# The null key's values go through the output weights once; the sign moves into the centring and the rounded input's copy ahead of the gate's scale

**Profile.** The page is one execution under the profiler, slowest core; times in us unless marked ns, Lnnn a source line. Parts: engine busy times, 40 slices in busy tenths (PEclk is TensorE's granted clock), DMA queues, the critical chain, the costliest instruction groups (busy, mean ns, idle before and its releaser), DMA issues.

```text
span 77.1 us, 1612 instructions; the slowest of 8 cores (76.1 to 77.1 us)
## 1 busy us (share of the span) xinstructions
PE 68.8 (89%) x464; PEld 56.0 (73%) x465; DVE 47.7 (62%) x128; ACT 34.0 (44%) x86; POOL 22.3 (29%) x40
## 2 busy tenths in 40 slices
PE   1999999969849599999999999999999999986960
PEld 0332863658748379989989899999897969965940
DVE  2431238764799969959589799598400175746850
ACT  1500292550593992956939839915111036014010
POOL 4360019029610100100101005502988800531000
PEclk9999999999999999999999999999999999999999
DMA  0899999992000000000000000000000000000000
GB/s 0 223 170 276 310 293 354 307 321 81 0 13 0 4 0 0 0 0 0 0 8 0 0 0 0 0 0 0 8 8 0 0 0 8 0 0 0 0 0 15
DMA packets 1804, 4.63 MB, mean 60 GB/s; under 512 B 220, under 2 KB 516, under 8 KB 1796
## 3 DMA queue, kind: packets, MB, share of 16 engines
q1 hardware_dynamic: 1652, 4.26, 18.9%
q10 hardware_dynamic: 144, 0.27, 1.5%
HBM read 4.50 MB, written 0.03 MB: 59 GB/s over the span
## 4 chain that ended last, share of the span: by engine, by line
PE 75%; DVE 12%; issue 8%; POOL 1%; DVEq 0%; ACT 0%; POOLq 0%; ACTq 0%
PE probsT L803 9%; PE probsT L883 9%; PE scores L768 7%; PE scores L770 6%; PE scores L769 6%; PE attn L768 5%; PE attn L770 5%; PE attn L769 5%; PE attn L879 4%; PE scores L782 4%; PE scores L871 3%; PE probsT L895 2%; DVE part_max L550 2%; PE attn L911 2%; DVE pT_lo L573 2%
## 5 line engine op out<-in xcount | busy, mean ns | idle before, releaser
L432 ACT CAST pT_hi<-probsT 128x512 fp32r<-128x512 f32 x21 | 11.8, 594 | 13.4 <-PE probsT L803 13.4
L550 DVE TENSOR_REDUCE part_max<-scores 128x1 f32<-128x512 f32 (+1 forms) x21 | 13.9, 678 | 5.7 <-PE scores L794 4.7
L441 ACT ACTIVATE probs<-scores,neg_max 128x512 f32<-128x512 f32 (+1 forms) x21 | 14.1, 691 | 2.3 <-DVE neg_max L555 2.3
L573 DVE TENSOR_TENSOR pT_lo<-probsT,pT_hi 128x512 fp32r<-128x512 f32 x21 | 13.7, 683 | 0.2
L803 PE MATMUL probsT<-ident,probs 128*128 128x128 f32 x84 | 11.3, 273 | 0.9 <-DVE pT_lo L573 0.9
L803 PEld LDWEIGHTS probsT<-ident,probs 128*128 128x128 f32 x84 | 9.8, 141 | 1.8 <-issue 1.1
L351 POOL TENSOR_SCALAR inv_rows<-ones,inv_sum 128x128 f32<-128x128 f32 x7 | 2.6, 371 | 25.1 <-DVE inv_sum L566 25.1
L768 PE MATMUL scores<-ctxT_hi,qk_hi 128*128 128x512 f32 (+1 forms) x18 | 8.0, 444 | 1.3 <-ACT probs L441 1.2
L883 PE MATMUL probsT<-dense 128*128 128x512 bf16 x20 | 7.6, 535 | 1.7 <-DVE dense L631 1.6
L879 PE MATMUL attn<-ones 128*128 128x128 f32 x64 | 7.9, 280 | 0.0
L768 PE MATMUL attn<-pT_hi,ctx_hi 128*128 128x256 f32 (+1 forms) x24 | 7.9, 330 | 0.0
(11 more groups left out here) (137 smaller groups left out, 114.8 us busy)
## 6 DMA issues: line engine op xcount, KB each, us to landing
ctx<-in_ctx SPq DMA_DIRECT2D x1, 768.0 KB, 9.5
ffn<-in_ffn SPq DMA_DIRECT2D x1, 768.0 KB, 12.1
wk<-in_wk SPq DMA_DIRECT2D x2, 256.0 KB, 5.2
ctxT<-in_ctxT SPq DMA_DIRECT2D x2, 256.0 KB, 5.5
wv<-in_wv SPq DMA_DIRECT2D x1, 512.0 KB
wo<-in_wo SPq DMA_DIRECT2D x1, 512.0 KB
wq<-in_wq ACTq DMA_DIRECT2D x1, 260.0 KB, 3.4
wq<-in_wq SPq DMA_DIRECT2D x1, 256.0 KB, 6.8
```

Source lines behind the costliest of these rows:

```text
L432: nc.scalar.copy(pT_hi[:, c, rows_of(t)], probsT[:, c, :]).then_inc(pT_hi_ready, 1)
L441: nc.scalar.activation(probs[:, t % PROBS, c0:c1], scores[:, k, 0:c1 - c0], ACT.Exp, bias=neg_max[:, t:t + 1], accum_out=part_sum[:, t, k: ...
L550: dve.tensor_reduce(part_max[:, t, k:k + 1], scores[:, k, 0:c1 - c0], AX.X, ALU.max).then_inc(maxima_found, 1)
L573: dve.tensor_tensor(pT_lo[:, c, rows_of(t)], probsT[:, c, :], pT_hi[:, c, rows_of(t)].bitcast(F32), ALU.subtract).then_inc(pT_lo_ready, 1)
```

**Timings so far.**

| what | value |
|---|---|
| time, median of 3 | 78.87 us (78.63 to 79.05) |
| time of the profiled execution | 78.65 us |
| its span (slowest core, core 2) | 77.1 us |
| busy: PE, DVE, ACT, POOL | 68.8 (89%), 47.7 (62%), 34.0 (44%), 22.3 us (29%) |
| chain that ended last | PE 75%, DVE 12%, issue 8% |
| products `scores<-null_row,null_value` (L857) | 12, from 54.4 to 62.1 us |
| PE's waits in the loop over tiles | 1.2 us before tile 2's scores (until 22.21), 0.9 us before transposes (until 26.53) |
| GpSimd: last `ctx_lo` done | 20.54 us |
| `out` store, wait for its landing | 1.1 us |
| granted TensorE clock | 1.00 on all cores |

**Computes.**

```python
# x: (8, 56, 128), ctx: (8, 1500, 128), 16 heads of 64, one extra null key/value
def stable_layernorm(x, g):
    x = x / max(x, axis=-1)                    # divides by a signed maximum
    return (x - mean(x)) * rsqrt(var(x) + 1e-5) * g
def xattn(x, context):
    x = stable_layernorm(x, g_in)
    q = x @ Wq;  k, v = split(context @ Wkv)
    k = concat([null_kv[0], k]);  v = concat([null_kv[1], v])   # for every head
    attn = softmax(q * 64 ** -0.5 @ k.T)
    return stable_layernorm(heads_joined(attn @ v) @ Wo, g_out)
def ffn(x):                                    # int8 activations, ternary weights
    return bitlinear(silu(bitlinear(x, w_gate)) * bitlinear(x, w_up), w_down)
x = x + xattn(layernorm(x), ctx)
x = x + ffn(layernorm(x))
```

**Patch.** The null key's probabilities are no longer taken from the transposed tiles. VectorE multiplies column 0 of each tile's probabilities by the inverse sum (128x1, 7 times); ScalarE's queue writes the 128x7 result into a scratch tensor in HBM and reads it back as 16 heads x 56 queries. The null value, spread by heads over a 128x8x16 tensor, goes through the output weights in 8 products beside tiles 1 and 2 (`null_output`), and one product of 16 heads adds it to the output ahead of the last `project`. The 12 products in `values_of`, GpSimd's six steps and the load of the null value are gone. In the tail, z is centred and multiplied by the sign in one instruction, the mean is signed beside it, and the residual takes GpSimd's root as it is; `yqT` is copied ahead of `gate_scale`.

```diff
-                pool.tensor_tensor(rstd[0:N, :], var_eps[0:N, :], minus_half[0:N, :], ALU.pow).then_inc(root_done, 1)
+                pool.tensor_tensor(root_out[0:N, :], var_eps[0:N, :], minus_half[0:N, :], ALU.pow).then_inc(root_done, 1)
             def repeat_inverses(t):
                 pool.wait_ge(inv_ready, t + 1)
                 pool.tensor_scalar(inv_rows[:, t, :], ones[:], inv_sum[:, t:t + 1], 1.0, ALU.mult, ALU.mult
                                    ).then_inc(inv_rows_ready, 1)
-
-            def null_probabilities(g):
-
-                cols = group_cols(g)
-
-                pool.wait_ge(pT_lo_ready, BANKS * GROUPS[g][1])
-                pool.wait_ge(spread_copied, g + 1)
-                pool.tensor_tensor(null_sum[0:1, cols], pT_hi[0:1, 0, cols].bitcast(F32),
-                                   pT_lo[0:1, 0, cols].bitcast(F32), ALU.add).then_inc(null_sum_ready, 1)
-                pool.wait_ge(null_sum_ready, g + 1)
-                pool.tensor_tensor(null_row[0:1, cols], null_sum[0:1, cols], spread[0:1, 0:cols.stop - cols.start],
-                                   ALU.mult).then_inc(null_row_ready, 1)
...
+            pool.wait_ge(heads_cleared, 1)
+            for e in range(2):
+                pool.affine_select(null_heads[half[e]], null_heads[half[e]], pattern=[[2, PAIRS], [-1, H]],
+                                   compare_op=ALU.not_equal, fill=1.0, base=e, channel_multiplier=0
+                                   ).then_inc(heads_marked, 1)
             pool.wait_ge(constants_set, 2)
-            root()
+            root(rstd)
             pool.wait_ge(x_averaged, 1)
             pool.tensor_scalar(xc[0:N, :], xin[0:N, :], x_moments[0:N, 0:1], 1.0, ALU.subtract, ALU.mult
                                ).then_inc(xc_ready, 1)
@@ -402,22 +404,23 @@
             low_ctxT(2)
             for k in range(BANKS):
                 low_ctx(k)
+            pool.wait_ge(wq_loaded[0], 16)
+            pool.wait_ge(heads_marked, 2)
+            pool.tensor_scalar(null_heads[:], null_heads[:], null_value, 1.0, ALU.mult, ALU.mult
+                               ).then_inc(heads_ready, 1)
             for t in range(TILES):
                 repeat_inverses(t)
-                if t == TILES - 2:
-                    null_probabilities(0)
-            null_probabilities(1)
             round_weights(0)
-            null_probabilities(2)
             round_weights(1)
             round_weights(2)
-            root()
+            root(out_rstd)
             pool.wait_ge(x_averaged, 1)
             pool.wait_ge(signed_ready, 1)
-            pool.tensor_scalar(x2_mean[0:N, :], z_mean[0:N, :], signed_rstd[0:N, :], x_moments[0:N, 0:1],
+            pool.wait_ge(root_done, 2)
+            pool.tensor_scalar(x2_mean[0:N, :], signed_mean[0:N, :], out_rstd[0:N, :], x_moments[0:N, 0:1],
                                ALU.mult, ALU.add).then_inc(x2_mean_ready, 1)
-            root()
+            root(rstd)
             pool.wait_ge(x2_mean_ready, 1)
             pool.wait_ge(x2c_ready, 1)
             pool.tensor_scalar(x2[0:N, :], x2c[0:N, :], x2_mean[0:N, :], 1.0, ALU.add, ALU.mult).then_inc(x2_ready, 1)
...
                 if t >= PROBS:
                     act.wait_ge(probsT_ready, BANKS * (t - PROBS + 1))
+
+                    act.wait_ge(null_found, t - PROBS + 1)
                 act.wait_ge(neg_max_ready, t + 1)
                 for k in range(BANKS):
                     c0, c1 = bank_cols(k)
...
+            def copy_null_out():
+                act.wait_ge(null_out_filled, 1)
+                nc.scalar.copy(null_out[0:H, :], side[0:H, 0:D]).then_inc(null_out_ready, 1)
+
             def copy_spread(g):
                 cols = group_cols(g)
...
                     act.wait_ge(attn_drained, g)
-                    act.wait_ge(null_row_ready, g)
                 nc.scalar.copy(spread[:, 0:width], side[:, 0:width]).then_inc(spread_copied, 1)
             act.dma_start(wq0[:], a["wq0"]).then_inc(wq_loaded[0], 16)
@@ -498,12 +506,20 @@
                 exps(t)
                 if t > 0:
                     high_part(t - 1, LATE)
+                if t == 3:
+                    copy_null_out()
                 if t == 4:
                     copy_spread(0)
+
+            act.wait_ge(null_found, TILES)
+            act.dma_start(scratch.rearrange("(t p) -> p t", p=P), null_rows[:], allow_slow_non_contiguous=True
+                          ).then_inc(null_written, 16)
             high_part(TILES - 1, EARLY)
             high_part(TILES - 1, LATE)
             copy_spread(1)
             copy_values(0)
+            act.wait_ge(null_written, 16)
+            act.dma_start(null_probs[0:H, :], scratch.rearrange("(h q) -> h q", q=N)).then_inc(null_loaded, 16)
             copy_spread(2)
             copy_values(1)
             copy_values(2)
...
+
+            def null_row(t):
+                dve.wait_ge(inv_ready, t + 1)
+                dve.tensor_tensor(null_rows[:, t:t + 1], probs[:, t % PROBS, 0:1], inv_sum[:, t:t + 1], ALU.mult
+                                  ).then_inc(null_found, 1)
             def low_part(t, banks):
...
                 low_part(t - 1, EARLY)
+                null_row(t - 1)
             sum_rows(TILES - 1)
             invert_sums(TILES - 1)
             low_part(TILES - 2, LATE)
+            null_row(TILES - 1)
             low_part(TILES - 1, EARLY)
             for k in range(3):
                 sum_weights(k)
...
             chain([dve.tensor_scalar(z_mean[0:N, :], z_sum[0:N, :], 1.0 / D, None, ALU.mult)])
-            chain([dve.tensor_scalar(z[0:N, :], z[0:N, :], z_mean[0:N, :], None, ALU.subtract)])
             done(signed)
+            centred = step(dve.tensor_scalar(z[0:N, :], z[0:N, :], z_mean[0:N, :], sign[0:N, :],
+                                             ALU.subtract, ALU.mult))
+            dve.tensor_tensor(signed_mean[0:N, :], z_mean[0:N, :], sign[0:N, :], ALU.mult).then_inc(signed_ready, 1)
+            dve.wait_ge(xc_ready, 1)
+            done(centred)
             dve.wait_ge(root_done, 2)
-            dve.tensor_scalar(signed_rstd[0:N, :], rstd[0:N, :], sign[0:N, :], None, ALU.mult).then_inc(signed_ready, 1)
-            dve.wait_ge(xc_ready, 1)
-            dve.wait_ge(signed_ready, 1)
-            dve.scalar_tensor_tensor(x2c[0:N, :], z[0:N, :], signed_rstd[0:N, :], xc[0:N, :], ALU.mult, ALU.add
+            dve.scalar_tensor_tensor(x2c[0:N, :], z[0:N, :], out_rstd[0:N, :], xc[0:N, :], ALU.mult, ALU.add
                                      ).then_inc(x2c_ready, 1)
             dve.wait_ge(x2c_ready, 1)
@@ -723,11 +747,11 @@
             dve.wait_ge(squares_summed, 1)
             dve.tensor_scalar(var_eps[0:N, :], square_sum[0:N, :], 1.0 / D, EPS, ALU.mult, ALU.add).then_inc(root_asked, 1)
+            dve.wait_ge(yT_filled, 1)
+            dve.tensor_scalar(yqT[:], side[:, 0:N], ROUND, None, ALU.subtract).then_inc(yT_ready, 1)
             dve.wait_ge(root_done, 3)
             dve.tensor_scalar(gate_scale[0:N, :], step_in[0:N, :], rstd[0:N, :], wmean[0:N, 0:1],
                               ALU.mult, ALU.mult).then_inc(gate_scale_ready, 1)
-            dve.wait_ge(yT_filled, 1)
-            dve.tensor_scalar(yqT[:], side[:, 0:N], ROUND, None, ALU.subtract).then_inc(yT_ready, 1)
             dve.wait_ge(gate_scale_ready, 1)
             chain([dve.tensor_tensor(hidden_scale[0:N, :], gate_scale[0:N, :], up_ratio[0:N, :], ALU.mult)])
             chain([dve.reciprocal(eps_hidden[0:N, :], hidden_scale[0:N, :])])
...
                     pe.wait_ge(spread_copied, g)
+                else:
+                    pe.wait_ge(null_out_ready, 1)
                 if g > 1:
...
                 if g == 0:
-                    pe.wait_ge(value_weights_loaded, 3 * 16)
+                    pe.wait_ge(value_weights_loaded, 2 * 16)
                 else:
                     pe.wait_ge(values_ready, g)
-                h0, h1 = READY[g], READY[g + 1]
-
-                pe.wait_ge(null_row_ready, g + 1)
-                pairs = [((h0 + 1 - e) // 2, (h1 + 1 - e) // 2) for e in range(2)]
-                for e, (p0, p1) in enumerate(pairs):
-                    nulls = null_row[:].rearrange("a (p e n) -> a e p n", e=2, n=N)[:, e, p0:p1, :]
-                    nc.tensor.matmul(values_bank[half[e], p0:p1, :], null_value[:], nulls, start=True, stop=False)
-
                 pe.wait_ge(attn_drained, g + 1)
-                for e, (p0, p1) in enumerate(pairs):
-                    for p in range(p0, p1):
-                        h = 2 * p + e
-                        last = nc.tensor.matmul(values_bank[half[e], p, :], wv[:, h, :],
-                                                attnT[:, h * N:(h + 1) * N], start=False, stop=(p == p1 - 1))
+                for h in range(READY[g], READY[g + 1]):
+                    last = nc.tensor.matmul(values_bank[half[h % 2], h // 2, :], wv[:, h, :],
```

(62 more changed lines are left out.)

**After the run.** Slower: a run takes 13.2% more time than it did.

The changed kernel takes 89.4 us (median of 4 runs, 88.36 to 89.61) against 78.8 us: a ratio of 1.1316, with a 95% interval of 1.1222 to 1.1409. The profiled execution, the shortest of the four, took 88.36 us against 78.65; both it and its span are 9.7 us longer. Some executions of every kernel show a lower granted clock on a few cores and take longer for it; the ratios here leave them out.

The account below looks back on a forecast made before the run. TensorE was taken as full from 27 us to the last projection, with the chain of short steps setting the end behind it. Middle 0.35 us plus tail 0.75 us made 1.1 us: 78.87 to 77.8 us, range 76.9 to 78.6.

Parts of the forecast that it names:

- the landing time: Store of the null rows, ahead of ScalarE's second spread copy: up to 8 us from the issue counted as free.
- the bad case: 896 stores of 4 bytes land late and hold ScalarE: 81 us for a 13 us store; slower in any way 0.07.
- Products of the null value beside tiles 1 and 2 cost nothing: 8 products with the output weights, about 0.9 us twice, fall into TensorE's waits of 1.2 and 0.9 us: counted 0.
- The 12 null products were worth 1.15 us on the chain: Removing the 12 null products saves 0.34, 0.5 and 0.3 us on the chain, together 1.15 us.
- The one product in their place costs 0.2 us: The one product that replaces the 12 null products is two instructions, 0.2 us.
- ScalarE's wait for the last null row takes back 0.6 us: ScalarE waits to issue the store; high parts start near 50.7 us, weight sums slip to about 54.4: about 0.6 us lost.
- the middle: Null products gone, less their replacement and ScalarE's wait for the last null row: 0.35 us net gain.
- The tail gives 0.75 us: Residual 0.3 us sooner without the separate signed root; rounded input copied ahead of gate_scale, gate products about 0.45 us forward.

**Why the prediction was wrong.**

It forecast 77.8 us, in the range 76.9 to 78.6, and the kernel took 89.4. **The main cause is the store of the null row.** 896 numbers of 4 bytes each are written close together into HBM, and this store lands 9.2 to 17.9 us after its issue. With the store alone laid out anew, as 128 runs of 28 bytes (the numbers read back then stand in another order), it landed in 1.4 to 2.8 us and the kernel took 78.25 us: some 11 us are the store's.

The prediction named this danger (a late store holds ScalarE ahead of the second copy of the spread sums, free up to 8 us, 81 us for a landing after 13) and gave 0.07 to all ways to end slower. **The step that failed is the landing time**, which its sum took as free: 17.7 us on the slowest core, where it counted on no more than 8. It was given no row of its own: the only store in the trace was the output's, 28 KB in long rows with a wait of 1.1 us, and nothing there resembled 896 stores of 4 bytes. The path of the damage was as described. ScalarE waited 12.5 us for the landing at 67.9 us, VectorE for ScalarE's copy, TensorE for VectorE, and the last scaling started 7.5 us late.

The price of the bad case was too low. Its two figures do not go together (5 us beyond the free 8 would make 82.8 us and not 81; some 10 us were free, as on the core whose store landed after 9.2 us the last scaling was not late), and two costs were left out. One is the clock. TensorE had been without work since about 62 us, and the granted clock fell from 1.00 to 0.50 (from 2.4 to 1.2 GHz) at about 66 us. The products up to the first reading of the output took 1.8 us more than before the change, and the tail, filled with products at half the clock, 10.92 us where the same tail took 10.16 with the store in runs of 28 bytes. The other is the reading back, which took 3.0 to 4.8 us in place of 2.0 to 2.5. On the core whose store landed after 13.8 us TensorE waited for these rows until 68.5 us, and that core's span was 83.7 us, against 75.9 with the store in runs of 28 bytes. So moving ScalarE's wait elsewhere would hardly have saved the kernel: on the slowest core the rows were there at 71.2 us and TensorE used them at 71.5 (argued from the trace, not run).

What makes such a store late was settled as far as this, with one run of each kernel but eight cores in each; in these kernels the rows read back come from x, so the null key's probabilities are left out. It is not the DMA engines' work on small runs: the same 896 runs into SBUF landed in 2.2 us, with as much of the engines' time. It does not grow with their number: 384 of them landed in 8.6 to 16.4 us. It is not the size of 4 bytes: 64 bytes apart, all 896 landed in 2.3 to 4.6 us, and 16 bytes apart in 3.2 to 5.3 us. What is left is the crowding of many small writes in the same few bytes of HBM. Whether it is the same 64 bytes that count, or a small region as such, stays open, since the spacing changed both; 128 runs of 28 bytes filled the same 3.5 KB quickly, which speaks for the number of writes to one place. Open too are whether the writes must come from different DMA engines, and whether one core storing alone would be as late as eight at once.

In the Trainium skill, the section "Specifications" of "DMA: Bandwidth & Descriptors" has the DMA engines read, modify and write below 512 bytes; runs of 28 bytes that landed in 1.4 to 2.8 us show that this alone is no long delay. Its section "Anatomy of one DMA — SWDGE (gpsimd) path", which is on transfers issued by GpSimd, puts most of a fixed cost of about 2 us into the receipt of the last write, and quotes that this can be "a surprisingly long delay especially when the write target is HBM". This store was issued from ScalarE's queue; its trace has the same order of things, with the packets over by 52 us and the landing at 67.9, but a delay far above 2 us.

The smaller steps, read from the kernel whose store goes out in runs of 28 bytes and, for the tail, from the kernel before with the tail's edits alone:

- *Products of the null value beside tiles 1 and 2 cost nothing.* Nearly: they took 1.0 us each, and the scores of tile 3 started 0.1 us later than before.
- *The 12 null products were worth 1.15 us on the chain.* A little more: 0.34, 0.64 and 0.33 us. The middle figure is the stretch from the spread transposes to the first projections, 6.15 us before and 5.51 after.
- *The one product in their place costs 0.2 us.* It took 0.35 us on the chain.
- *ScalarE's wait for the last null row takes back 0.6 us.* Right in mechanism, too small. The high parts began at 50.7 us, as forecast, the weight sums were done 1.3 us later, and TensorE reached the spread transposes at 55.69 in place of 55.16, although 0.34 us of products ahead of them were gone: 0.87 us, of which 0.1 us was there since the tiles before. The reason is that VectorE takes the mean of the weight sums only behind the last low part, and TensorE waits for that too.
- So the middle came out at 1.31 - 0.35 - 0.87, about 0.1 us (the last six projections start at 63.34 in place of 63.42), where the forecast was 0.35 us.
- *The tail gives 0.75 us.* The tail's edits alone gave 0.55 us (0.37 to 0.73). The silu did come 0.74 us sooner, but the product behind it only 0.46 us: it now stood behind the three small steps that turn `gate_scale` into the rounding's floor. They end at 70.24 us, as `gate_scale` itself came only 0.25 us sooner (69.22 in place of 69.47). Then TensorE, whose filling products used to end last, waited for VectorE. The term was taken from one branch, and the other was not followed to where they meet.

Without the late store the kernel takes 78.25 us and not 77.8: the forecast gain was right in sign and twice too large. Nearly all of what is gained is the tail's, as the tail's edits alone make 78.3 us; moving the null key brought nothing that these runs can tell from zero.

**What to carry to other kernels.**

A round trip through HBM to turn a column into rows can fail on the layout of its writes: 896 packed runs of 4 bytes landed after 9.2 to 17.9 us, the same bytes as 128 runs of 28 after 1.4 to 2.8. Let each partition write its numbers as one run and let the read put them in order (such a read was not run here), and look at the landing time of the very pattern before anything waits on it. If a step that an in-order engine waits for has no row in the trace, its time is not a detail of the bad case but the widest term of the sum, and the range should say so. Where a wait leaves TensorE without products, as from 62 to 69.5 us here, count the products behind it at half the clock as well.

**What the runs showed of the hardware.**

- A store of 3.5 KB landed in 1.4 to 2.8 us (128 runs of 28 bytes into HBM), in 2.2 us (896 runs of 4 bytes into SBUF), in 2.3 to 4.6 us (896 runs, 64 bytes apart in HBM), in 3.2 to 5.3 us (16 bytes apart) and in 9.2 to 17.9 us (packed). The DMA engines were through with the packets of the packed one by 52 us, 16 us before it landed. Issuing it took ScalarE's queue 0.38 us for the packed store and 0.34 us for the runs of 28 bytes, so the issue does not show what is coming.
- On two cores whose packed store landed early (9.2 and 9.6 us), ScalarE stood still for 8.9 and 7.9 us with nothing in the kernel to wait for. A store of 1.5 KB, packed in the same way, did this too (7.5 us on the one core whose store landed in 8.6 us). On all eight cores the share of time of one instruction queue's four packets rose from 0.1 to 0.2% before the change to 0.5 to 0.6% with the packed store; with the store in runs of 28 bytes, into SBUF or spaced it was 0.1 to 0.3%. So the packets of instructions took longer beside the crowded writes; that ScalarE stood still for this reason is not shown.
- Reading the 3.5 KB back took 3.0 to 4.8 us behind the packed store and 2.0 to 2.5 us behind the store in runs of 28 bytes.
- TensorE had no product from 62 us. Its granted clock was 1.00 in the stretch from 62 to 64 us, 0.89 in the next two, 0.50 from 66 to 74 us, and 1.00 again in the stretch from 76 to 78 us, after filling products that began at 73.5 us.
